# The first attention of the next batch taken into the turn ahead

### Which function is being tuned?

```python
x = x + xattn(layernorm(x), ctx, ctx, L0 weights, masks)      # "first attention"
x = x + experts(layernorm(x), Wg, W1, W2, ...)                # probs = sigmoid(x@Wg+bg); weights = probs*(probs>0.5)
                                                              # h = relu(x@W1[e]+b1[e]); y = h@W2[e]+b2[e]; sum of weights*y
x = x + xattn(layernorm(x), ctx, ctx, L1 weights, mask)       # "second attention"
x = x + mix(layernorm(x), W_r, W_k, W_v, mu_r, mu_k)          # sigmoid(xr@W_r) * (relu(xk@W_k)**2 @ W_v)
```

### What was edited?

The first attention gets new tables. In the turn of batch `f`, the norm and query of batch `f+2` run at positions 52 to 61 and its query stack is filled there, and the scores of batch `f+1` begin at position 8 instead of 18; its later steps move forward with them (`TURN`, `TURN_NEXT`). The mask and the stack of keys for the next batch are also made in the turn ahead. Turn 0 does the whole first attention of batch 1 (`TURN_0`) and the front part of batch 2 (`TURN_0_NEXT`). Of the first attention's idle products those of turn 0 stay. Three steps of the mixing block and of its norm are placed some positions later (`LAST`). The hardware loop covers one turn less, and that turn is written out. In the parts cut from the diff ScalarE, VectorE and GpSimd take their positions from the same tables in the same way.

```diff
--- before.py
+++ after.py
@@ -56,14 +56,18 @@
 
 FIRST = dict(mean0=0, count=5, var0=3, scale0=6, query=7, by_query=(18, 19, 21, 22), turn_max=26, by_key=(32, 33, 35, 36),
              values=39, project=43, mean1=47, var1=50, scale1=53, logits=55)
-SECOND = dict(mean0=2, var0=5, scale0=9, query=10, by_query=(23, 24, 27, 28), turn_max=31, by_key=(38, 39, 40, 42),
-             values=47, project=53)
-LAST = dict(mean1=26, var1=29, scale1=34, mix_r=37, mix_k=42, mix_v=45)
+SECOND = dict(mean0=2, var0=5, scale0=9, query=10, by_query=(23, 24, 27, 28), turn_max=31, by_key=(38, 39, 40, 42), values=47, project=53)
+LAST = dict(mean1=26, var1=32, scale1=37, mix_r=40, mix_k=45, mix_v=48)
 LAST_BESIDE = dict(mean1=15, var1=17, scale1=19, mix_r=25, mix_k=33, mix_v=35)
 
 
 
-NEXT_MASK = FIRST["project"] + 1
+FILL_NEXT = dict(count=44)
+TURN_0 = dict(keys=0, mean0=0, var0=3, scale0=6, query=7, by_query=(18, 19, 21, 22), turn_max=26, by_key=(31, 32, 34, 35),
+              values=38, project=41, mean1=44, var1=46, scale1=48, logits=50)
+TURN_0_NEXT = dict(count=42, keys=37, mean0=52, var0=55, scale0=59, query=60)
+TURN = dict(by_query=(8, 10, 12, 14), turn_max=17, by_key=(23, 25, 27, 29), values=32, project=36, mean1=40, var1=43, scale1=46, logits=48)
+TURN_NEXT = dict(count=39, keys=36, mean0=52, var0=55, scale0=58, query=60)
 SPLIT_LATE, GATED_LATE = 1, 0
 TURN_GATES = 3
 
@@ -98,6 +102,17 @@
     return LAST_BESIDE if f is None and a2 is not None else LAST
 
 
+def first_steps(f, a1):
+
+    if a1 is None:
+        return ()
+    if f is None:
+        return ((0, FIRST), (1, FILL_NEXT))
+    if isinstance(f, int) and f == 0:
+        return ((1, TURN_0), (2, TURN_0_NEXT))
+    return ((a1, TURN),) if last_batch(a1) else ((a1, TURN), (a1 + 1, TURN_NEXT))
+
+
 def is_step(at_pos, kind, c, every):
 
     return 0 <= at_pos < POSITIONS and FFN[at_pos][0] == kind and FFN[at_pos][2] % every == c
@@ -109,8 +124,9 @@
     turn(0, 1, None, None)
     turn(1, 2, 0, None)
     turn(2, 3, 1, 0)
-    with eng.Fori(3, B - 1) as b:
+    with eng.Fori(3, B - 2) as b:
         turn(b, b + 1, b - 1, b - 2)
+    turn(B - 2, B - 1, B - 3, B - 4)
     turn(B - 1, None, B - 2, B - 3)
     turn(None, None, B - 1, B - 2)
     turn(None, None, None, B - 1)
@@ -358,20 +374,19 @@
 
         def turn(f, a1, a2, a3):
             for at_pos in range(POSITIONS):
+                for b, times in first_steps(f, a1):
+                    if at_pos == times.get("keys"):
+                        stack_keys(at[0], b)
+                    if at_pos == times.get("count", POSITIONS) + 2:
+                        stack_mask(at[0], b)
+                    if at_pos == times.get("query", POSITIONS) + 1:
+                        stack_queries(at[0], b, f is None)
+                    if at_pos == times.get("turn_max", POSITIONS) + 1:
+                        stack_max(at[0], b)
                 if a1 is not None:
-                    if at_pos == 0 and not (isinstance(a1, int) and a1 == 0):
-                        stack_keys(at[0], a1)
-                    if f is None and at_pos == FIRST["count"] + 2:
-                        stack_mask(at[0], a1)
-                    if at_pos == NEXT_MASK + 2 and not last_batch(a1):
-                        stack_mask(at[0], a1 + 1)
-                    if at_pos == FIRST["query"] + 1:
-                        stack_queries(at[0], a1, f is None)
                     if f is None and at_pos == LATE_KEYS:
                         store_keys(0)
                         store_keys(1)
-                    if at_pos == FIRST["turn_max"] + 1:
-                        stack_max(at[0], a1)
                     if f is None and at_pos == FIRST["values"]:
                         stack_second_mask()
                 if f is None and a1 is not None and at_pos == POSITIONS - 1:
@@ -622,8 +637,9 @@
                         expert_out(f, e, c, a1 + 1 if a1 is not None and not last_batch(a1) else None)
                     if at_pos == TURN_GATES:
                         turn_gates(f)
+                for b, times in first_steps(f, a1):
+                    first_attention(at_pos, b, times)
                 if a1 is not None:
-                    first_attention(at_pos, a1)
                     if f is None and at_pos == 0:
                         project_keys(0)
                         centre_query_weights(0)
@@ -646,12 +662,14 @@
 
         def attention(c, n, times, at_pos, b, idle):
 
-            if at_pos == times["mean0"]:
+            if at_pos == times.get("mean0"):
                 ln_centre(n, b, c.misc)
-            if at_pos == times["var0"]:
+            if at_pos == times.get("var0"):
                 ln_var(n, b, c.misc2)
-            if at_pos == times["scale0"] - 1:
+            if at_pos == times.get("scale0", 0) - 1:
                 query(c, n, b)
+            if "by_query" not in times:
+                return
             for u in range(4):
                 if at_pos == times["by_query"][u]:
                     scores_by_query(c, b, u, idle)
@@ -672,18 +690,17 @@
             if at_pos == times["var1"]:
                 ln_var(n, b, var_bank)
 
-        def first_attention(at_pos, b):
-            if isinstance(b, int) and b == 1 and at_pos == 0:
+        def first_attention(at_pos, b, times):
+            if isinstance(b, int) and b == 1 and at_pos == times.get("mean0"):
                 pe.wait_ge(s_ld["x"], 32)
-            if isinstance(b, int) and b == 0 and at_pos == FIRST["count"]:
+            if at_pos == times.get("count"):
                 count_masked(b)
-            if at_pos == NEXT_MASK and not last_batch(b):
-                count_masked(b + 1)
-            if at_pos == FIRST["mean0"]:
+            if at_pos == times.get("mean0"):
                 wait_past(pe, s_gz, b)
-            attention(at[0], ln[0], FIRST, at_pos, b, 0 if isinstance(b, int) and b == 0 else IDLE_BY_QUERY)
-            second_norm(at[0], ln[1], FIRST, at_pos, b, at[0].misc, at[0].misc2)
-            if at_pos == FIRST["logits"]:
+            attention(at[0], ln[0], times, at_pos, b, IDLE_BY_QUERY if times is TURN_0 else 0)
+            if "mean1" in times:
+                second_norm(at[0], ln[1], times, at_pos, b, at[0].misc, at[0].misc2)
+            if at_pos == times.get("logits"):
                 logits(b)
 
         def second_attention(at_pos, b, idle):
@@ -836,12 +853,14 @@
             nc.scalar.activation(kr, kr, ACT.Square).then_inc(s_ka, 1)
 
         def attention(c, n, times, at_pos, b, alone):
-            if at_pos == times["mean0"] + 1:
+            if at_pos == times.get("mean0", POSITIONS) + 1:
                 square(n, b, c.misc)
-            if at_pos == times["var0"] + 1:
+            if at_pos == times.get("var0", POSITIONS) + 1:
                 inverse_root(n, b, c.misc2)
-            if at_pos == times["query"] + 1:
+            if at_pos == times.get("query", POSITIONS) + 1:
                 split_query(c, b, alone)
+            if "by_query" not in times:
+                return
             if at_pos == times["turn_max"] + 1:
                 copy_max(c, b)
             for v in range(4):
...
@@ -1157,10 +1180,11 @@
                         masks()
                         dve.wait_ge(s_mask0, 1)
                         mask_now(a1)
-                    if at_pos == NEXT_MASK - 4 and not last_batch(a1):
-                        mask_now(a1 + 1)
-                    if at_pos == NEXT_MASK + 1 and not last_batch(a1):
-                        mask_rows(a1 + 1)
+                    for b, times in first_steps(f, a1):
+                        if times is not FIRST and at_pos == times.get("count", 0) - 4:
+                            mask_now(b)
+                        if times is not FIRST and at_pos == times.get("count", POSITIONS) + 1:
+                            mask_rows(b)
                     if f is None and at_pos == 1:
...
```

More of the change, by code:

```diff
@@ L862, in turn @@
                         keep_query_weights(0)
-                    attention(at[0], ln[0], FIRST, at_pos, a1, f is None)
+                    for b, times in first_steps(f, a1):
+                        attention(at[0], ln[0], times, at_pos, b, f is None)
                     if f is None and at_pos == LATE_KEYS + 1:
@@ L869, in turn @@
                         load_second_weights(0)
-                    if at_pos == FIRST["mean1"] + 1:
+                    times = first_steps(f, a1)[0][1]
+                    if at_pos == times["mean1"] + 1:
                         square(ln[1], a1, at[0].misc)
-                    if at_pos == FIRST["var1"] + 1:
+                    if at_pos == times["var1"] + 1:
                         inverse_root(ln[1], a1, at[0].misc2)
-                    if at_pos == FIRST["scale1"] + 1:
+                    if at_pos == times["scale1"] + 1:
                         split_xn(a1)
-                    if at_pos == FIRST["logits"] + 1:
+                    if at_pos == times["logits"] + 1:
                         gate_exp(a1)
```

(25 more changed lines are left out.)

### What did one profiled run look like?

How to read it: one execution, slowest core, us unless ns; L and a number is a source line. 1 busy time by engine, 2 the same in 40 slices (tenths; PEclk the granted TensorE clock), 3 DMA queues, 4 the chain that set the end, 5 groups by cost and what they waited for, 6 DMA issues and landing times.

```text
span 446.0 us, 9119 instructions
## 1 busy us (share of the span) xinstructions
PE 410.3 (92%) x3244; PEld 363.5 (82%) x3244; DVE 308.6 (69%) x608; ACT 200.0 (45%) x453; POOL 61.5 (14%) x92
## 2 busy tenths in 40 slices
PE   4989999999999999999998999899999999998985
PEld 2776798788888897889788978898888888877864
DVE  3643655667776689668876888588867796675554
ACT  2012635453645364536444554546453645452222
POOL 0000412240112010300130113011201111112000
PEclk9988999999999999999999999999999999999999
DMA  7683350105020502150025003410332031000200
GB/s 223 136 280 101 77 130 4 38 21 71 7 56 10 74 7 49 29 73 7 20 59 71 6 7 69 60 13 8 71 45 29 6 65 29 11 23 1 35 16 12
DMA packets 25546, 22.87 MB, mean 51 GB/s; under 512 B 10736, under 2 KB 24112, under 8 KB 25008
## 3 DMA queue, kind: packets, MB, share of 16 engines
q1 hardware_dynamic: 23792, 16.57, 20.7%
q10 hardware_dynamic: 1728, 5.94, 4.0%
HBM read 8.25 MB, written 2.10 MB: 23 GB/s over the span
## 4 chain that ended last, share of the span: by engine, by line
issue 38%; PE 32%; DVE 8%; DMA 7%; POOL 6%; ACT 6%; SPq 2%; POOLq 1%; DVEq 0%; ACTq 0%
DMA att_q_stack<-att_q_split 4%; POOL experts_sum L1223 4%; PE hidden L555 2%; PE expert_out L570 2%; PE att_misc L514 2%; PE expert_out L572 2%; PE expert_out L571 2%; PE hidden L557 2%; PE hidden L556 2%; POOL att_v_stack L1215 2%; PE att_scores L486 2%; ACT reluH L819 1%; DMA att_q_stack<-att_negmax_T 1%; PE hidden L592 1%; PE att_scores L519 1%
## 5 line engine op out<-in xcount | busy, mean ns | idle before, releaser
L819 ACT ACTIVATE reluH<-hidden 128x512 fp32r<-128x512 f32 x128 | 75.3, 594 | 98.1 <-PE hidden L557 96.4
L1073 DVE SCALAR_TENSOR_TENSOR reluL<-hidden,reluH 128x512 fp32r<-128x512 f32 x128 | 87.2, 686 | 34.1 <-ACT reluH L819 33.4
L555 PE MATMUL hidden<-ffn_xnH,w1H 128*128 128x256 f32 (+1 forms) x256 | 86.4, 337 | 0.4 <-DVE ffn_xnL L1048 0.4
L1223 POOL TENSOR_TENSOR experts_sum<-experts_sum,rows 128x256 f32<-128x256 f32 x48 | 35.2, 734 | 284.2 <-DVE rows L1092 284.2
L556 PE MATMUL hidden<-ffn_xnL,w1H 128*128 128x256 f32 (+1 forms) x256 | 71.9, 281 | 0.0
L557 PE MATMUL hidden<-ffn_xnH,w1L 128*128 128x256 f32 (+1 forms) x256 | 71.9, 281 | 0.0
L570 PE MATMUL expert_out<-reluH,w2H 128*128 128x256 f32 x224 | 68.8, 307 | 0.0
L572 PE MATMUL expert_out<-reluH,w2L 128*128 128x256 f32 x224 | 63.0, 281 | 0.0
L571 PE MATMUL expert_out<-reluL,w2H 128*128 128x256 f32 x224 | 63.0, 281 | 0.0
L555 PEld LDWEIGHTS hidden<-ffn_xnH,w1H 128*128 128x128 f32 x256 | 48.5, 190 | 3.1 <-issue 0.4
L556 PEld LDWEIGHTS hidden<-ffn_xnL,w1H 128*128 128x128 f32 x256 | 48.6, 190 | 1.5
(11 more groups left out here) (160 smaller groups left out, 785.6 us busy)
## 6 DMA issues: line engine op xcount, KB each, us to landing
att_q_stack<-att_q_split SPq DMA_DIRECT2D x46, 128.0 KB, 4.4
att_q_stack<-mask_rows SPq DMA_DIRECT2D x10, 512.0 KB, 4.8
att_exp<-w_dram ACTq DMA_DIRECT2D x3, 1024.0 KB, 5.6
att_k_stack<-k_parts SPq DMA_DIRECT2D x90, 16.0 KB
weights_staged<-w_dram ACTq DMA_DIRECT2D x1, 1024.0 KB, 11.3
outT_dram<-x SPq DMA_DIRECT2D x8, 128.0 KB, 4.2
x<-xT_dram ACTq DMA_DIRECT2D x1, 896.0 KB, 5.9
rows<-ctxT_dram SPq DMA_DIRECT2D x2, 256.0 KB, 4.4
```

The costliest lines, as they stand in the source:

```text
L555: nc.tensor.matmul(o, w1H[:, e, cols], row(xnH, b % 2), start=True, stop=False)
L819: nc.scalar.activation(rH[e % 2][:, c:c + 2, :].rearrange("p k c -> p (k c)"), hp[c // 2][:, :], ACT.Relu).then_inc(s_rH, 1)
L1073: nc.vector.scalar_tensor_tensor(rL[e % 2][:, c:c + 2, :].rearrange("p k c -> p (k c)"), hp[c // 2][:, :], 0.0, rH[e % 2][:, c:c + 2, :].r ...
L1223: nc.gpsimd.tensor_tensor(acc[:, :], acc[:, :], yt, ALU.add).then_inc(s_acc, 1)
```

### How long did it take before?

| | before |
|---|---|
| median of 3 runs | 447.93 us (447.38 to 449.52) |
| profiled execution | 447.81 us, span 446.0 us |
| PE (TensorE products) busy | 410.3 us, 92% |
| PEld (weight loads) busy | 363.5 us, 82% |
| DVE (VectorE) busy | 308.6 us, 69% |
| ACT (ScalarE) busy | 200.0 us, 45% |
| POOL (GpSimd) busy | 61.5 us, 14% |
| granted TensorE clock, mean | 0.992 of full speed |

### What was expected?

TensorE was taken to set the time in the steady turns. 447.9 - 14.9 saved + 13.8 of new waits gave about 446.8, lowered to 445.8 us for a quicker stack DMA; range 438.5 to 451.

### Did it help?

Slower: a run takes 2.5% more time than it did.

The changed kernel takes 458.88 us (median of 4 runs, 457.43 to 462.94) against 447.98 us: ratio 1.0253, 95% interval 1.0178 to 1.0327. It is slower by about 11 us, and the whole interval lies above 1. The profiled execution is the slowest of the four, 462.94 us with a span of 461.2 us, against 446.0 us before.

A forecast was written before the change was run, and what follows sets the result against it.

The forecast's parts named there:

- 14.9 us saved: First attention of batches 2 to 7: idle products and query-stack wait go, 6 x 2.48 us.
- 13.8 us of new waits: Six changed turns: three new or longer waits (x, row maximum, transposes), together 2.3 us per turn.
- 1 us for a quicker DMA: Query stack's DMA: maybe a little quicker in the steady state, no other transfer beside it; 446.8 lowered to 445.8 us.
- only moved: Norms and query products of the first attention: only moved to the turn before, with no cost of their own counted.
- The hole before the scores: First attention, each turn: 12 idle products, then 0.89 us waiting for the query stack; 2.48 us gone in six turns.
- The wait for x: Turn's start, second norm: the first norm's centring no longer fills time there, so the wait grows by 0.4 us.
- The maxima's DMA: Transposes to first scores by key: chain of 4.24 us, six positions some 2.5 us; wait 1.3 to 1.7, say 1.4.
- The transposes: Transposes of the maxima: 1.6 us after the last scores by query start, maxima split at 2.17; wait about 0.5 us.
- Turn 0: Batch 1 keeps its idle products in turn 0; fill, last turn with experts and drain stay nearly as they are.

### Why was the prediction wrong?

The prediction was 445.8 us, slightly faster: 14.9 us saved, 13.8 us of new waits, 1 us for a quicker DMA; measured were 458.88 us. The main cause of the loss is the wait for the maxima: the scores by key of the first attention stand six positions behind the transposes of its maxima, while copy and DMA take longer, so TensorE stands still for about 1.4 us in each of the six turns. With that wait alone taken away (the maxima of the batch before used instead), and with it the stretches at half clock behind it, the kernel took 449.19 us, 9.7 us less than the changed kernel and only 0.4% (0.2 to 0.5%) above the kernel before. There turn 0 still takes 50.8 us instead of 46.4, while the six steady turns are together 3.7 us shorter than before.

The prediction knew of this wait and had its size. Without it its own sum would come to 437.4 us (445.8 - 6 x 1.4), and the kernel without it took 449.19: 11.8 of the 13.1 us that it missed by lie elsewhere. The step that failed is that all the rest stays as it was, in turn 0 and for the steps that are "only moved", together with too short a wait at the transposes. In the profile, turn 0 is 4.4 us longer, and an undisturbed steady turn has 3.8 us of new or longer holes (1.05 at the transposes, 1.41 at the maxima's DMA, 0.28 at x, 0.67 and 0.37 later), where the forecast had 2.3; with the 2.48 us gone, and a hole of 0.40 us beside it, that makes 0.9 us, and the turn took 1.0 us longer. Term by term:

- **The hole before the scores, counted at its full 2.48 us a turn.** The changed trace shows it gone. But removed by itself it is worth less: in the kernel before, with this hole alone removed (the query stack of the batch before used, no idle products), the six turns fell from 273.8 to 262.5 us together and the time to 438.04 us, 9.7 us less, not 14.9. There the second attention sets the next limit: its scores waited for their own query stack until 13.04 us behind the start of its norm, which waits for x at the turn's start. Before, they came 15.05 us behind the norm without a wait, so about 2.0 us could be taken out ahead of them. The changed kernel doesn't get to this limit: there they come at 14.44 us without a wait, since the waits for the maxima, 2.46 us together, stand in the same stretch. It gets there only without the maxima's DMA and with the transposes three positions later (12.90 us). Nor is it a fixed length: with the scores of the first attention put back to positions 18 to 22, the second's came 11.62 us behind the norm without a wait. Timeline of TensorE before: the second attention's norm, the first attention's query, the second attention's first scores.

```profile
232.13 0.69 PE L453 MATMUL att_misc<-x,centre_w 128*128 x2 [0.86 <-DVE x L1097]
...
234.78 0.70 PE L464 MATMUL att_misc<-x,w_all 128*128 x2 [0.23 <-ACT ln_rows L765]
...
247.18 0.56 PE L486 MATMUL att_scores<-att_k_stack,att_q_stack 112*128 112x128 f32 x4
```

- **The wait for x, forecast 0.4 us longer.** 0.89 us became 1.16 in the turn compared, 0.27 longer: about right.
- **The maxima's DMA, forecast 1.4 us a turn.** 1.25 us of waiting, a hole of 1.41: right. From the transposes (252.04) to the scores by key (255.79) it took 3.75 us, the DMA's issue and landing 2.93 of it; the forecast had 4.24 from the fill, and the 1.4 was chosen below the 1.7 that this would give, so the close fit is partly luck.
- **The transposes, forecast 0.5 us.** 0.89 us of waiting, a hole of 1.05. From the start of the last scores by query (249.36) to the end of the split of the maxima it took 2.63 us, where the forecast took the 2.17 us of the kernel before: in its place early in the turn the first attention's last two reductions come in VectorE's order behind the second attention's query and its split (248.25 to 249.71), with a rest of the experts' ReLU between them, and the last began 1.46 us after its scores did. Timeline of VectorE, after:

```profile
248.25 0.47 DVE L1031 SCALAR_TENSOR_TENSOR att_q<-att_xn,columns,keep 128x256 f32<-128x256 f32 x1
...
249.28 0.43 DVE L1036 TENSOR_TENSOR att_q_split<-att_q,att_q_split 128x256 fp32r<-128x256 f32 x1 [0.15 <-ACT att_q_split L793]
249.62 0.68 DVE L1041 TENSOR_REDUCE att_negmax<-att_scores 128x8 f32<-128x512 f32 x1
250.22 0.68 DVE L1094 SCALAR_TENSOR_TENSOR reluL<-hidden,reluH 128x512 fp32r<-128x512 f32 x1
250.82 0.68 DVE L1041 TENSOR_REDUCE att_negmax<-att_misc 128x8 f32<-128x512 f32 x1
```

  How much this hole costs beside the other isn't settled: with the maxima's DMA out of the way, three more positions for the transposes gave next to nothing (448.42 against 449.19 us), as the second attention's scores then waited for their stack.
- **Turn 0, forecast to stay nearly as it was.** It went from 46.4 to 50.8 us, and took 50.8 us with the maxima of the batch before, too. It now holds a whole first attention and the front of the next. The longest waits of TensorE in turn 0, after:

```profile
PE att_misc L468 <- DVE x L1118: 1.8, 1, 1.8
PE att_misc L540 <- DVE att_ctx L1056: 1.3, 1, 1.3
PE att_misc L472 <- ACT ln_rows L777: 0.9, 2, 0.6
PE att_misc L545 <- DVE ffn_xn L1024: 0.8, 1, 0.8
```

  All its waits add up to 5.0 us, against 2.1 in the kernel before (there the first two of these were 0.7 and 0.4 us, the last two not among them). To make room, the projection stands three positions behind the weighing of the values instead of four, and the norms have been drawn together. The other 1.5 us show as busy time of TensorE (45.90 instead of 44.38 us), which would be the moved products. This is read from the trace; no run took turn 0 apart.
- **Norm, query and stack, "only moved".** In the steady turn the trace has waits that weren't there. TensorE after, in the turn compared, the second attention's projection and then an expert's output, each with the product ahead of it:

```profile
281.75 0.28 PE L572 MATMUL hidden<-ffn_xnH,w1L 128*128 x1
282.24 0.70 PE L540 MATMUL att_misc<-att_ctx,w_all 128*128 128x256 f32 x2 [0.22 <-DVE att_ctx L1056]
...
283.73 0.47 PE L561 MATMUL gate_rows_ps<-gate_T,sel 128*128 x1
...
284.52 0.36 PE L585 MATMUL expert_out<-reluH,w2H 128*128 128x256 f32 x1 [0.32 <-DVE rows L1113]
```

  The projection waits for VectorE behind the division of the softmax (a hole of 0.37 us), the expert's output for VectorE's sum of the outputs (0.67 us). One hole of 0.40 us that the sum didn't count has gone: the first attention's query used to wait for ScalarE (234.78 in the timeline before). The moved norm stands in this stretch, but so do the five steps of the mixing block and its norm that were placed three positions later; which of them makes these waits is not shown.
- **The granted clock, not in the sum.** Before, it was at full from turn 0 on. In the profiled run after, three of the six turns have a stretch at 0.50, that is 1.2 instead of 2.4 GHz, behind the two holes, at 1.7 us each: about 5 us of that run's 15.2. The Trainium skill (TensorE: Matmul & The Clock Gate, Part 1: The HAM clock gate) says that throttled is the default and activity releases it, with these two levels; the trace agrees, with 1.00 ahead of the holes and 0.50 behind them. Nine idle products put into the maxima's wait kept the clock up behind it, but the median stayed at 459.03 us; one run of that kernel had a granted clock of 0.996 and took 457.36 us, 10.5 us above the kernel before beside it. So the clock isn't the main cause; its share of the typical run is open.

In the profiled runs the 15.2 us are, rounded: turn 0 4.4, turns 1 to 6 9.3 (5.1 of them clock), 1.4 in the fill, 0.2 at the end. The fill's share says nothing: the turn border stood between 49.8 and 52.9 us in kernels whose fill is the same.

Moving the scores of the first attention back beside the second's, with the stack still computed ahead, took 458.18 us: without the long holes, but with many short waits, which don't explain all of it. So an early or a late place alone isn't the cause; that each place needs room for the chain behind it fits these runs, but no table of places tried here was faster than the kernel before.

### What carries over to other kernels?

A wait that is removed is worth its length only up to the next chain that was hidden behind it. Before counting it, look for the next step on the same engine that depends on a DMA, and measure from its trigger to its use how much sooner it could run: in the kernel before about 2.0 us, not 2.48. That room changes when the other engines' work is put in another order. When steps are moved into positions, give each pair that has a DMA or another engine between it the time that the trace shows for that pair, and look at the turn that has to hold the moved and the unmoved work together.

### What was not expected of the hardware?

Two holes of 1.05 and 1.41 us, the one shortly behind the other, were followed by over 3 us at half clock in three of six turns and by none in the other three of the same execution. In the profile of the kernel that used the maxima of the batch before, and so had only the first hole, none of the turns 1 to 6 shows a lowered clock.
